# Two-block vision mixer on one core: experts' outputs scattered plainly to two rows a token, and norms by tile statistics with fp32 transposes

## The chip, the core and the metric

One core of a Trainium2 chip runs the whole program in one launch. The metric is the device time in microseconds (us) of that launch. The engines are TensorE (PE, matmuls; PEld is its weight load), VectorE (DVE), ScalarE (ACT), GpSimd (POOL) and SyncE (SP, which only issues transfers here). They run their own instruction streams and wait for each other by semaphores.

## What is computed

The input is an image batch of (2, 32, 32, 64), that is 2048 tokens of 64 channels. Four layers follow, each as `x = x + layer(norm(x))`, where norm takes each token's mean and variance over its 64 channels.

```python
x = x + attention(_ln_c(x))    # 8x8 windows, 8 heads, scores normed over keys, no softmax
t = t + ffn0(_ln_t(t))         # 8 experts, all computed for each token, two gated ones kept
x = x + spectral(_ln_c(x))     # rfft, Legendre transform, mixing of channels, and back
t = t + ffn1(_ln_t(t))         # 8 gated experts (silu(h1) * h3) @ w2, top two of a token
def _ln_c(v, eps=1e-06):
    m = jnp.mean(v, axis=-1, keepdims=True)
    s = jnp.var(v, axis=-1, keepdims=True)
    return (v - m) / jnp.sqrt(s + eps)
```

In the last layer `out = sum over the two picked experts of gate * y`, so each token gets exactly two contributions.

## The kernel before

The residual `X` stays in SBUF as 128 partitions x 16 tiles x 64 channels of fp32 (token 16p + j is in partition p, tile j). All instructions are written by hand, engine by engine, in the order in which they run; semaphores tie them together. Matmuls take fp32 values as a high and a low fp16 half (`hi`, and `lo = value - hi`).

**A norm** (L = 0 to 3, one ahead of each layer) goes over four groups of four tiles. DVE centres a group (`centre`: L1075 sum, L1076 mean, L1077 subtract into `xc`), ACT squares it (L785), DVE sums the squares (L1083), ACT takes the root (L789), DVE inverts and scales (L1086, L1088). ACT then writes the high half of two copies of each row to `xrow` (L794), DVE the low half (L1092). PE transposes both halves as fp16 (L413, eight 128x128 transposes a group), and ACT copies the high columns out of PSUM, DVE the low ones at the same time (L276, L283 in norm 0, L287 or L290 in the others). In norm 0 the columns go out in two orders. What reads them is: in norm 0 the attention's first matmuls (L445), in norm 1 and 3 the logits (L612), in norm 2 the Fourier matmuls (L625). `xrow` of norm 3 is also what the last layer gathers from: SP stores it to `rows_x` in DRAM (L395).

**The last layer (ffn1)** sorts the 4096 token-expert pairs into NBLK = 39 blocks of 128 rows, each block of one expert, the rest padded. DVE works the picks out, PE multiplies one-hot maps (L707), and DVE reads from them for each slot the row (`row_i`, L1361) and the gate. Then for each block b:

- POOL gathers its 128 rows from `rows_x` by an indirect transfer (L1038), six blocks ahead. Gather b+4 waits for the transposes of block b+1 (`tp_rdy`).
- PE transposes the block (L724, two each), multiplies by w1 and w3 in two halves (L739, twelve matmuls each), and by w2 (L751, L752). The order is: transposes of b+1, first half of b, outputs of b-2, second half of b, outputs of b-1.
- ACT takes silu (L952) and the high half (L937), DVE the product with the other branch (L1395) and the low half (L1378). A half's matmuls wait for the product of the same half of the block before (`gg_rdy`), since they write the PSUM bank it reads.
- ACT and DVE scale the result by the gate (L945, L1382) into one of four buffers `ys`.
- POOL adds the 128 rows to DRAM by an indirect transfer with accumulation (L1049), even blocks into `out`, odd ones into `sum_odd`. It waits for the scatter two blocks before. Both arrays have been filled ahead (`out` with X, L393; `sum_odd` with zeros, L391).

After the last block POOL adds `sum_odd` to `out` in one accumulating transfer (L1053).

Gathers and scatters alternate on POOL's one queue: gather b+6, then scatter b.

Of the kernel before, what the change touches and what calls it, by code (L numbers as in the profile page):

```python
# [27 lines left out]
ALU = mybir.AluOpType  # L28
# [22 lines left out]
def build(nc, inp, out):  # L51
    ctx = ExitStack()
    with ctx:
# [20 lines left out]
        xc = at(20 * K, 1024).rearrange("p (j c) -> p j c", c=C)  # L74
        sq = at(24 * K, 1024).rearrange("p (j c) -> p j c", c=C)
# [93 lines left out]
        pad_row = at(139 * K, NBLK)  # L169
        own_row = RT[:, 240:241]  # L170
# [13 lines left out]
        identf = sb("identf", [64, 64])  # L184
        scratch = sb("scratch", [P, 1])
        GH = sb("gateH", [P, 16], F16)
# [3 lines left out]
        bv2 = sb("bv2", [P, 256], F16)  # L190
# [7 lines left out]
        def bank(n, m=1):  # L198
# [6 lines left out]
        ln_xc, ln_sq, ln_xn, ln_hi, ln_lo, ln_tp, xs_hi, xs_lo = [sem(s) for s in (  # L205
            "ln_centred", "ln_squared", "ln_normed", "ln_hi", "ln_lo", "ln_transposed", "xs_hi", "xs_lo")]
# [12 lines left out]
        LD_SMALL = 13 * 16  # L219
# [17 lines left out]
        ld_rt, st_init, st_rows, gathered = sem("ld_routing"), sem("st_init"), sem("st_rows"), [sem(f"gathered{n}") for n in range(4)]  # L237
        added = [sem("added_even"), sem("added_odd")]
# [32 lines left out]
        def by_position(copy, g, s):  # L271

            src = bank(2 * g + s).bitcast(F16)[:, 0:BANK].rearrange("p (j b v) -> p j v b", j=4, v=8)
            dst = (XH, XL)[s].rearrange("p (u v h b) -> p u v h b", u=8, v=8, h=2)
            u0 = 4 * (g % 2)
            return copy(dst[:, u0:u0 + 4, :, g // 2, :], src)  # L276

        def columns(copy, L, g, s):

            src = bank((2 * g if L == 0 else 2 * (g % 2)) + s).bitcast(F16)[:, 0:BANK]  # L280
            if L == 0:
                for y in range(2):
                    ins = copy(windowed((XHw, XLw)[s], g, 0, y), src.rearrange("p (j b v) -> p j b v", j=4, v=8))  # L283
                return ins
            dst = (XH, XL)[s][:, g * BANK:(g + 1) * BANK]
            if L != 2:
                return copy(dst, src)  # L287

            for b in range(2):
                ins = copy(dst.rearrange("p (j o b t) -> p j o b t", j=4, o=2, b=2)[:, :, :, b, :],  # L290
                           src.rearrange("p (j b o t) -> p j b o t", j=4, b=2, o=2)[:, :, b, :, :])
            return ins
# [1240 lines left out]
```

## Time and profile before

| | |
|---|---|
| median of 3 runs | 514.73 us (512.6 to 516.25) |
| the profiled execution | 515.78 us, its span 514.0 us |
| granted TensorE clock over the span | 0.844 |
| PE, DVE, ACT, POOL busy | 67%, 69%, 49%, 35% |
| attention, from the first instruction | 0 to 191 us |
| ffn0 with norm 1 | 192 to 262 us |
| spectral layer with norm 2 | 262 to 318 us |
| norm 3, routing and its maps | 318 to 358 us |
| the 39 blocks of ffn1 | 358 to 498 us |
| closing transfers | 498 to 514 us |

The span runs from the first to the last instruction; 1.8 us of the execution lie outside it. A timeline row gives start, length, engine, line, operation, output and inputs, count, and in brackets how long the engine sat idle before and what ended that.

### The profile page before, as it was taken

To read this page: it belongs to the slowest core of one execution; us is meant where nothing else is said; L and a number is where in the kernel's file an instruction comes from. 1 tells how busy PE (TensorE), PEld (TensorE's weight loads), DVE (VectorE), ACT (ScalarE), POOL (GpSimd) and SP (SyncE) were. 2 spreads that over 40 slices of the span, in tenths; PEclk is the share of its full clock that TensorE was granted. 3 is DMA by queue.
4 is the path that set the end of the run, shared out by engine and by line. 5 is a ranking of instruction groups with operands and counts; after the bars stand their busy time and mean duration, and the time that the engine had idled before them with its cause. 6 is when DMAs were issued, how large, how long until landed. Compare 5 with 4: busy or idle time off the path is not lost.

```text
span 514.0 us, 14478 instructions
## 1 busy us (share of the span) xinstructions
PE 346.1 (67%) x5707; PEld 272.8 (53%) x5707; DVE 355.8 (69%) x681; ACT 252.6 (49%) x492; POOL 179.8 (35%) x122
## 2 busy tenths in 40 slices
PE   0349879769979633899817675305788888787850
PEld 0328765348866232688716673303566656565640
DVE  6988868889868758568993314794477767776750
ACT  3757843366813316677545422610356655655540
POOL 8100000110000120355792004000477777777761
PEclk9979989879989875699955697555799999999975
DMA  5000000000084704255000061200122222222222
GB/s 165 0 2 4 3 3 3 0 3 4 3 305 175 302 4 140 62 132 151 26 0 2 4 262 55 84 0 0 37 26 33 27 31 31 28 32 29 28 14 43
DMA packets 14354, 28.94 MB, mean 56 GB/s; under 512 B 8324, under 2 KB 8966, under 8 KB 12872
## 3 DMA queue, kind: packets, MB, share of 16 engines
q1 hardware_dynamic: 7288, 23.71, 13.4%
q0 software_dynamic: 7008, 4.36, 6.9%
q8 instruction: 48, 0.79, 0.6%
q14 instruction: 10, 0.08, 0.1%
HBM read 25.21 MB, written 4.03 MB: 57 GB/s over the span
## 4 chain that ended last, share of the span: by engine, by line
PE 41%; DVE 16%; issue 6%; ACT 4%; DMA 1%; POOL 1%; another core or an unknown queue 1%; ACTq 0%; DVEq 0%
PE ps L739 13%; PE ps L599 5%; PE ps L751 4%; PE ps L584 3%; DVE arena L1395 2%; PE ps L650 2%; DVE arena L1092 2%; ACT arena L952 2%; PE ps L663 2%; PE ps L518 1%; PE ps L707 1%; DVE arena L1180 1%; PE ps L413 1%; PE ps L683 1%; PE ps L724 1%
## 5 line engine op out<-in xcount | busy, mean ns | idle before, releaser
L739 PE MATMUL ps<-arena 128*128 128x128 f16 x936 | 76.0, 229 | 20.0 <-DVE arena L1395 13.2
L952 ACT ACTIVATE arena<-ps 128x384 f32<-128x384 f32 x78 | 38.2, 490 | 82.5 <-PE ps L739 78.6
L739 PEld LDWEIGHTS ps<-arena 128*128 x936 | 55.8, 100 | 36.1 <-issue 29.8
L1395 DVE TENSOR_TENSOR arena<-ps,arena 128x384 f32<-128x384 f32 x78 | 43.4, 556 | 36.6 <-ACT arena L952 28.3
L1006 POOL TENSOR_TENSOR arena<-arena 128x512 f16<-128x512 f32 x8 | 9.3, 1157 | 160.3 <-ACT arena L868 160.3
L1038 POOL DMA_INDIRECT arena<-rows_x,arena x39 | 39.4, 1010 | 51.2 <-DVE arena L1361 38.6
L413 PE MATMUL ps<-ident,arena 128*128 128x128 f16 x128 | 15.0, 310 | 53.9 <-DVE arena L1092 52.3
L1378 DVE TENSOR_TENSOR arena<-arena 128x384 f16<-128x384 f32 x78 | 42.9, 550 | 0.3
L413 PEld LDWEIGHTS ps<-ident,arena 128*128 128x128 f16 x128 | 13.0, 143 | 55.6 <-DVE arena L1092 36.9
L1017 POOL TENSOR_TENSOR arena<-arena 64x768 f16<-64x768 f32 x16 | 26.3, 1643 | 39.2 <-ACT arena L873 39.2
L751 PE MATMUL ps<-arena 128*128 x234 | 38.3, 229 | 2.0 <-DVE arena L1382 1.6
L937 ACT CAST arena<-arena 128x384 f16<-128x384 f32 x78 | 39.5, 507 | 0.1
L599 PEld LDWEIGHTS ps<-arena 128*128 128x128 f32 x256 | 36.1, 196 | 5.0 <-issue 0.3
L1049 POOL DMA_INDIRECT out<-arena x20 | 32.9, 1643 | 14.9 <-DVE arena L1382 10.4
L752 PE MATMUL ps<-arena 128*128 x234 | 35.6, 195 | 0.0
L1049 POOL DMA_INDIRECT sum_odd<-arena x19 | 30.9, 1629 | 12.5 <-DVE arena L1382 6.8
L599 PE MATMUL ps<-arena 128*128 128x64 f32 x256 | 33.9, 270 | 0.0
L1148 DVE SCALAR_TENSOR_TENSOR arena<-ps,bprep,arena 32x512 f16<-32x512 f32 x32 | 23.9, 747 | 7.2 <-ACT arena L830 6.8
L1180 DVE RECIPROCAL arena<-arena 128x512 f32<-128x512 f32 x8 | 26.8, 3348 | 2.5 <-ACT arena L851 2.5
L751 PEld LDWEIGHTS ps<-arena 128*128 128x128 f16 x234 | 22.7, 97 | 10.6 <-issue 4.0
L473 PEld LDWEIGHTS ps<-arena 128*128 128x128 f16 x768 | 21.7, 98 | 12.3 <-DVE arena L1144 9.7
L830 ACT ACTIVATE arena<-ps,bprep 32x512 f16<-32x512 f32 x32 | 21.7, 678 | 12.3 <-PE ps L451 12.0
(207 smaller groups left out, 972.8 us busy)
## 6 DMA issues: line engine op xcount, KB each, us to landing
arena<-in_wc SPq DMA_DIRECT2D x8, 1024.0 KB, 10.2
arena<-in_w SPq DMA_DIRECT2D x16, 384.0 KB, 3.3
arena<-in_w SPq DMA_DIRECT2D x1, 1536.0 KB, 6.1
arena<-in_numbers SPq DMA_DIRECT2D x1, 1024.0 KB, 8.9
rows_x<-arena SPq DMA_DIRECT2D x1, 1024.0 KB, 3.9
arena<-in_wprep SPq DMA_DIRECT2D x1, 640.0 KB, 4.8
arena<-rows_x,arena POOLq DMA_INDIRECT x39
sum_odd<-in_zeros SPq DMA_DIRECT2D x1, 544.0 KB, 8.7
```

The source lines that it names most:

```text
L413: mm = pe.transpose(dst[:, j * P:(j + 1) * P], xrow[:, 4 * g + j, s, :], ident[:])
L599: mm = pe.matmul(o[:, e * C:(e + 1) * C], g32[it % 4][:, jt * P:(jt + 1) * P], W2g[:, e * C:(e + 1) * C], start=False, stop=(e == 7))
L739: mm = pe.matmul(bank(2 * w + half)[:, c * P:(c + 1) * P], wt.rearrange("p a n -> p (a n)"), xb[b % 2][:, i * P:(i + 1) * P], start=(i == ...
L751: pe.matmul(o[:, 0:2 * C], fh[n][:, cs], wt, start=(half == 0 and c == 0), stop=False)
L752: mm = pe.matmul(o[:, 0:C], fl[n][:, cs], wt[:, 0:C], start=False, stop=(half == 1 and c == 2))
L937: act.copy(fh[2 * odd + half], f32[half]).then_inc(gg_hi, 1)
L952: act.activation(s32[half], bank(half)[:, 0:HALF], ACT.Silu).then_inc(s_rdy, 1)
L1038: pool.indirect_dma_start(xg[b % 4], None, rows_x, bass.IndirectOffsetOnAxis(ap=row_i[:, b:b + 1], axis=0)).then_inc(gathered[b % 4], 16)
L1049: pool.indirect_dma_start((out, sum_odd)[b % 2], bass.IndirectOffsetOnAxis(ap=row_i[:, b:b + 1], axis=0), ys[b % 4], None, compute_op=ALU. ...
L1180: dve.reciprocal(rsc[cg % 2], rsc[cg % 2]).then_inc(scale_rdy, 1)
L1378: dve.tensor_tensor(fl[n], f32[half], fh[n], ALU.subtract).then_inc(gg_lo, 1)
L1395: dve.tensor_tensor(f32[half], bank(2 + half)[:, 0:HALF], s32[half], ALU.mult).then_inc(gg_rdy, 1)
```

## The change

**Norms.** DVE measures each tile by one BN_STATS instruction (count, mean and scaled variance of the even and of the odd elements), and six small instructions make mean and variance of eight tiles. ACT takes two roots, DVE two reciprocals. DVE then writes three groups of normed rows straight as fp32, twice side by side (`XN`, twelve TENSOR_SCALAR of one tile), ACT the fourth group (four ACTIVATE with scale and bias). PE transposes the fp32 rows with an fp32 identity (`ident32`, made by ACT from the fp16 one): four transposes a group in place of eight. ACT takes the high half from PSUM in fp32, and DVE then the low half (`lo = src - hi`), so that DVE waits for ACT where it went beside it. The rows for the gather are only made in norm 3: ACT writes the high half after the columns (`ln_hi`), POOL the low half (`rows_lo`). In ffn0 the three groups that are centred early are measured early.

**Scatter.** The routing map carries a sign for a token's second expert. DVE makes two lists of rows: `row_i` for the gather, and `row2_i` for the scatter, which names one row of `shares` for each slot (first share, second share, or for padding a row of the block's own). POOL scatters each block without accumulation and waits only for `ys_rdy`. Nothing is filled ahead: the stores to `out` and `sum_odd` are gone. After the last block SP loads both shares in two halves (four transfers), DVE adds them and X, and SP stores `out` in two halves.

```diff
+            def measure(tiles):
+                for j in tiles:
+                    ins = dve.bn_stats(stats[:, j, :], X[:, j, :])
+                ins.then_inc(ln_st, 1)
...
+            def norm(L, measured=0):
...
+                for g in range(NG - 1):
+                    for j in range(4 * g, 4 * g + 4):
+                        ins = dve.tensor_scalar(XN[L][:, j, :, :], X[:, j, :].unsqueeze(1).broadcast_to([P, 2, C]),
+                                                mu[:, j:j + 1], dev[:, j:j + 1], ALU.subtract, ALU.mult)
+                    ins.then_inc(ln_xn, 1)
...
             def columns_lo(L):
...
                 for g in range(NG):
-                    dve.wait_ge(ln_tp, NG * L + g + 1)
-                    columns(dve.tensor_copy, L, g, 1).then_inc(xs_lo, 1)
+                    dve.wait_ge(xs_hi, NG * L + g + 1)
+                    for hi, lo, src in columns(L, g):
+                        ins = dve.tensor_tensor(lo, src, hi, ALU.subtract)
+                    ins.then_inc(xs_lo, 1)
...
-                    for s in range(2):
-                        dst = bank((2 * g if L == 0 else 2 * (g % 2)) + s).bitcast(F16)
-                        for j in range(4):
-                            mm = pe.transpose(dst[:, j * P:(j + 1) * P], xrow[:, 4 * g + j, s, :], ident[:])
+                    for j in range(4):
+                        mm = pe.transpose(bank(g)[:, j * P:(j + 1) * P],
+                                          XN[L][:, 4 * g + j, :, :].rearrange("p n c -> p (n c)"), ident32[:])
...
+            for g in range(NG):
+                rows_lo(g)
...
-                if b >= 2:
-                    pool.wait_ge(added[b % 2], 16 * (b // 2))
-                pool.indirect_dma_start((out, sum_odd)[b % 2], bass.IndirectOffsetOnAxis(ap=row_i[:, b:b + 1], axis=0),
-                                        ys[b % 4], None, compute_op=ALU.add).then_inc(added[b % 2], 16)
-            for n in range(2):
-                pool.wait_ge(added[n], 16 * ((NBLK + 1 - n) // 2))
-            pool.dma_start(out[P:, :], sum_odd[P:, :], accum_op=ALU.add, max_dma_last_dim=4096).then_inc(st_out, 16)
+                if b == 0:
+                    pool.wait_ge(row2_rdy, 1)
+                pool.indirect_dma_start(shares, bass.IndirectOffsetOnAxis(ap=row2_i[:, b:b + 1], axis=0),
+                                        ys[b % 4], None).then_inc(scattered[b % 4], 16)
...
+            for h in range(2):
+                for k in range(2):
+                    r0 = k * (P + NTOK) + P
+                    sp.dma_start(Y12[k][:, 8 * h:8 * h + 8, :],
+                                 shares[r0:r0 + NTOK, :].rearrange("(p j) c -> p j c", p=P)[:, 8 * h:8 * h + 8, :]
+                                 ).then_inc(sums_ld[h], 16)
...
+                def sum_up():
+                    for h in range(2):
+                        js = slice(8 * h, 8 * h + 8)
+                        dve.wait_ge(sums_ld[h], 32)
+                        dve.tensor_tensor(Y12[0][:, js, :], Y12[0][:, js, :], Y12[1][:, js, :], ALU.add).then_inc(y_sum, 1)
+                        dve.wait_ge(y_sum, h + 1)
+                        dve.tensor_tensor(X[:, js, :], X[:, js, :], Y12[0][:, js, :], ALU.add).then_inc(sum_rdy, 1)
```

DVE's stream in norm 1 before (`mu`, `var`, `dev` are a tile's sum or mean, variance and root; the four groups repeat what stands once here):

```order
L1075 TENSOR_REDUCE mu<-arena 128x4
L1076 TENSOR_SCALAR mu<-mu 128x4
L1077 TENSOR_TENSOR arena<-arena,mu 128x256
L1083 TENSOR_REDUCE var<-arena 128x4 x4
L1086 RECIPROCAL dev<-dev 128x4
...
L1092 TENSOR_TENSOR arena<-arena 128x4x128 x4
L287 COPY arena<-ps 128x512 x4
L1206 TENSOR_TENSOR arena<-ps,small 128x128
```

The same place after:

```order
L1095 BN_STATS stats<-arena 128x6 x8
L1103 TENSOR_TENSOR parts<-stats 128x8
...
L1122 SCALAR_TENSOR_TENSOR shift<-mu,dev 128x4
L1125 TENSOR_SCALAR arena<-arena,mu,dev 128x128 x12
L1138 TENSOR_TENSOR arena<-ps,arena 128x512 x4
```

The four writes of low rows (L1092) have gone from between the scaling and the transposes, and the four copies out of PSUM (L287) are subtractions.

POOL's stream from its last preparation to the first scatters, before:

```order
L1023 TENSOR_SCALAR arena<-arena,small 128x32x32 x4
L1027 TENSOR_TENSOR arena<-arena 128x48x64
L1038 DMA arena<-rows_x,arena 128x256 x7
L1049 DMA out<-arena 2176x64
L1038 DMA arena<-rows_x,arena 128x256
L1049 DMA sum_odd<-arena 2176x64
```

After:

```order
L1046 TENSOR_SCALAR arena<-arena,small 128x32x32 x4
L1056 TENSOR_TENSOR arena<-arena 128x48x64
L1051 TENSOR_TENSOR arena<-arena 128x4x128 x4
L1068 DMA arena<-rows_x,arena 128x256 x7
L1079 DMA shares<-arena 9472x64
```

The four subtractions of `rows_lo` stand new ahead of the gathers, and every scatter names one array. The order of gathers and scatters is the same, and the closing transfer has left POOL's stream.

SP's last transfers after the change, which before ended with the store of `rows_x`:

```order
L393 DMA rows_x<-in_zeros 16x2048
L395 DMA rows_x<-arena 128x4096
L403 DMA arena<-shares 128x512 x4
L409 DMA out<-arena 128x512 x2
```

## Rows read from the trace of the kernel before

**Rows 1.** The page: busy us (share) xcount; a group's busy us, mean ns

```profile
PE 346.1 (67%) x5707; PEld 272.8 (53%) x5707; DVE 355.8 (69%) x681; ACT 252.6 (49%) x492; POOL 179.8 (35%) x122
...
L1006 POOL TENSOR_TENSOR arena<-arena 128x512 f16<-128x512 f32 x8 | 9.3, 1157 | 160.3 <-ACT arena L868 160.3
```

**Rows 2.** The loop of blocks: POOL's timeline over two blocks

```profile
387.65 1.59 POOL L1049 DMA_INDIRECT out<-arena  x1 [0.54 <-DVE arena L1382]
...
390.84 1.76 POOL L1049 DMA_INDIRECT sum_odd<-arena  x1 [0.31 <-issue]
...
394.43 1.59 POOL L1049 DMA_INDIRECT out<-arena  x1 [0.54 <-DVE arena L1382]
```

**Rows 3.** Both kinds of indirect transfer, by line: ns min/median/max

```profile
L1049 POOL DMA_INDIRECT out<-arena x20: 1552/1590/1799, 374.0 to 500.1; - x20
L1038 POOL DMA_INDIRECT arena<-rows_x,arena x39: 942/989/1315, 358.4 to 482.3; - x39
```

**Rows 4.** PE's transposes in the loop: block 3, 6 and 38

```profile
369.50 0.27 PE L724 MATMUL ps<-ident,arena 128*128 128x128 f16 x2
377.96 0.27 PE L724 MATMUL ps<-ident,arena 128*128 128x128 f16 x2
488.05 0.40 PE L724 MATMUL ps<-ident,arena 128*128 128x128 f16 x2
```

**Rows 5.** The loop's timeline, the second half of one block

```profile
389.60 0.95 PE L739 MATMUL ps<-arena 128*128 128x128 f16 x12
392.39 0.49 ACT L952 ACTIVATE arena<-ps 128x384 f32<-128x384 f32 x1 [2.00 <-PE ps L739]
```

**Rows 6.** Norms 1, 2, 3, first sum to first reader: stretch, busy (x) by engine, PEclk

```profile
192.20:205.28 13.08, 3.75 (x32) 3.25 (x32) 11.13 (x33) 7.40 (x17) 0.00 (x0) 0.54 0.45 140
262.13:273.17 11.04, 3.93 (x32) 3.16 (x33) 9.46 (x27) 6.42 (x18) 10.70 (x4) 0.50 0.00 0
317.92:332.31 14.39, 3.76 (x33) 3.26 (x33) 12.45 (x33) 7.41 (x17) 1.88 (x1) 0.55 0.26 107
```

**Rows 7.** Timeline of norm 1: DVE's low rows, PE's fp16 transposes

```profile
199.65 2.49 DVE L1092 TENSOR_TENSOR arena<-arena 128x512 f16<-128x512 f32 x4
202.75 1.86 PE L413 MATMUL ps<-ident,arena 128*128 128x128 f16 x16 [0.47 <-DVE arena L287]
```

**Rows 8.** Timeline: prices of like instructions, small, out of PSUM, fp32

```profile
309.71 1.21 PE L670 MATMUL ps<-identf,arena 64*128 64x64 f32 x16 [1.10 <-DVE arena L1300]
342.73 0.23 DVE L1330 TENSOR_TENSOR arena<-arena 128x64 f32<-128x64 f32 x1
317.20 0.69 DVE L1305 TENSOR_TENSOR arena<-arena,ps 128x512 f32<-128x512 f32 x1 [1.75 <-PE ps L683]
```

**Rows 9.** Timeline: DVE beside POOL in norms 0 and 3; L1077 by line

```profile
8.75 2.60 POOL L995 TENSOR_TENSOR WP<-arena,WP 64x1280 f16<-64x1280 f32 x1
8.77 2.86 DVE L1077 TENSOR_TENSOR arena<-arena,mu 128x256 f32<-128x256 f32 x1
318.37 1.45 DVE L1076 TENSOR_SCALAR mu<-mu 128x4 f32<-128x4 f32 x1
L1077 DVE TENSOR_TENSOR arena<-arena,mu x16: 424/426/2861, 7.8 to 322.8; 128x256 f32<-128x256 f32 x16
```

**Rows 10.** Timeline: DVE's next task after norm 0

```profile
27.74 1.09 DVE L1109 TENSOR_TENSOR arena<-arena 128x900 f16<-128x900 f32 x1 [2.03 <-ACT arena L811]
```

**Rows 11.** The end: timeline of the last result and the transfers after it

```profile
497.56 0.28 DVE L1382 SCALAR_TENSOR_TENSOR arena<-ps,arena 128x64 f32<-128x64 f32 x1 [1.48 <-ACT arena L945]
...
504.30 0.94 POOL L1053 DMA_DIRECT2D out<-sum_odd  x1 [2.66 <-issue]
```

**Rows 12.** Transfers by line: KB each, us from issue to landing

```profile
out<-sum_odd POOLq DMA_DIRECT2D x1, 512.0 KB, 5.4
out<-arena SPq DMA_DIRECT2D x1, 512.0 KB, 2.7
arena<-in_pctt SPq DMA_DIRECT2D x1, 256.0 KB, 3.5
```

More of the change, by code:

```diff
@@ L169, in build @@
         pad_row = at(139 * K, NBLK)
+        row_f, second = at(139 * K + 256, NBLK), at(139 * K + 512, NBLK)
+        row2_i = at(139 * K + 768, NBLK).bitcast(I32)
+        own_block, is_pad = [at(105 * K + 256 * n, NBLK) for n in range(2)]
+        Y12 = [at((148 + 4 * k) * K, 1024).rearrange("p (j c) -> p j c", c=C) for k in range(2)]
         own_row = RT[:, 240:241]
@@ L352, in _ @@
                              (wff.rearrange("p g c -> p (g c)"), "wfin"), (sel[:], "sel"), (bv2f, "bv"),
[L353 removed]
+                             (small[:], "small"), (FW[:], "dft")):
                 sp.dma_start(dst, inp[src]).then_inc(ld_small, 16)
@@ L806, in _ @@
             act.wait_ge(ld_small, LD_SMALL)
+            act.copy(ident32[:], ident[:]).then_inc(id_rdy, 1)
+            act.wait_ge(ld_x, 16)
             norm(0, 8)
@@ L1024, in _, with rows_lo @@
             ins.then_inc(pri_rdy, 1)
+            def rows_lo(g):
+                pool.wait_ge(ln_hi, g + 1)
+                pool.tensor_tensor(xrow[:, 4 * g:4 * g + 4, 1, :],
+                                   XN[3][:, 4 * g:4 * g + 4, :, :].rearrange("p j n c -> p j (n c)"),
+                                   xrow[:, 4 * g:4 * g + 4, 0, :], ALU.subtract).then_inc(ln_lo, 1)
             pool.wait_ge(w2_hi, 1)
             pool.tensor_tensor(W2lo, w2v, W2hi, ALU.subtract).then_inc(w2_rdy, 1)
+            for g in range(NG):
+                rows_lo(g)
             pool.wait_ge(row_rdy, 1)
             pool.wait_ge(st_rows, 32)
-            pool.wait_ge(st_init, 48)
             def gather(b):
@@ new lines, in _, with moments @@
+            measure.n = 0
+            def moments(js):
+                even, odd, both = [parts[:, n, js] for n in range(3)]
+                dve.tensor_tensor(even, stats[:, js, 1], stats[:, js, 4], ALU.add)
+                dve.tensor_tensor(odd, stats[:, js, 1], stats[:, js, 4], ALU.subtract)
+                link(dve.tensor_tensor(both, stats[:, js, 2], stats[:, js, 5], ALU.add))
+                dve.tensor_scalar(mu[:, js], even, 0.5, None, ALU.mult)
+                link(dve.tensor_tensor(odd, odd, odd, ALU.mult))
+                dve.scalar_tensor_tensor(var[:, js], odd, float(C // 4), both, ALU.mult, ALU.add).then_inc(ln_var, 1)
@@ new lines, in norm @@
+            def norm(L, measured=0):
+                halves = [slice(0, 8), slice(8, 16)]
+                for h in range(2):
+                    todo = [j for j in range(8 * h, 8 * h + 8) if j >= measured]
+                    if todo:
+                        measure(todo)
+                    moments(halves[h])
+                for h in range(2):
+                    js = halves[h]
+                    dve.wait_ge(ln_dev, 2 * L + h + 1)
+                    link(dve.reciprocal(dev[:, js], dev[:, js]))
+                g3 = slice(NT - 4, NT)
+                dve.scalar_tensor_tensor(shift[:, g3], mu[:, g3], -1.0, dev[:, g3], ALU.mult, ALU.mult).then_inc(ln_shift, 1)
+                for g in range(NG - 1):
[3 more added lines that the diff above has]
+                    ins.then_inc(ln_xn, 1)
```

180 lines of the change are left out of this document (88 added, 92 removed).

## The prediction

> **What bounds the kernel now.** Read the engines' busy time first [rows 1]: no engine is busy over 69% of the span, so the program is a chain through several engines and each stretch has to be read by itself. Two kinds of stretch are touched. The first are the four norms, in which PE has nothing to do but transposes: norm 1 takes 13.08 us from its first sum to the logits, with PE busy 3.75 of them and DVE 11.13 [rows 6]. DVE and ACT hand small pieces to each other there, and all of it is on the path.
>
> The second is the loop of 39 blocks. Take PE's transposes as its clock hand [rows 4]. From block 3 to block 6, three blocks, pass 8.46 us, 2.82 us each; POOL issues no transfer in most of that time. From block 6 to block 38, 32 blocks, pass 110.1 us, 3.44 us each. So something that starts at block 6 costs 0.62 us a block, 20 us in all. POOL's timeline says what is new: from scatter to the scatter two blocks on are 6.78 us, 3.39 a block, and POOL is never idle longer than 0.54, of which 0.30 stands before every transfer, waited for or not [rows 2]. A gather takes 0.99, a scatter 1.59 at the median and up to 1.80 [rows 3]. POOL's queue is full in the loop, although the page gives POOL only 35%.
>
> It is not the whole story. PE never waits for a gather in these rows. Where the pace is lost is seen on ACT [rows 5]: a half's twelve matmuls are issued from 389.60 to 390.55, and the silu on them starts at 392.39, with ACT idle for 2.00 us. PE's signal seems to arrive nearly 2 us late, and what lies over that time is POOL's scatter, 390.84 to 392.60 [rows 2]. So the full queue on POOL and the late signal fall together. Either POOL sets the pace, or its long scatters hold PE's signal; the trace doesn't tell which, and both get better with a shorter scatter.
>
> **The loop.** Removed are the accumulation and the wait for the scatter before. What a plain indirect scatter of 128 rows costs POOL isn't in the trace. The nearest rows are the gather, 0.99 (plain, indirect, other direction), and the scatter with accumulation, 1.59 (same direction) [rows 3]. The direct accumulating transfer at the end takes 0.94 [rows 11], so accumulation alone is no proof of a dear issue, nor is an index list, since the gather has one. I take 0.99, because the gather is the plain form and merges its rows, and keep 1.59 as the other end. POOL then needs 0.30 + 0.99 + 0.30 + 0.99 = 2.58 us a block, under the 2.82 of the blocks without scatters. The next limit is PE with its chain through ACT and DVE: 2.82 a block at the least. If signals still come late now and then, it is more; I take 3.0. That is 32 x (3.44 - 3.0) = 14 us. The ends are 32 x (3.44 - 2.82) = 20 us and nothing, if the scatter stays at 1.59.
>
> **The end.** The last result is there at 497.84 and the span ends at 514.0: 16.2 us, with the last scatter at 500.1 [rows 3], the accumulating transfer at 504.30, its landing 5.4 later at 509.7 [rows 11, 12], and 4.3 us in which no engine has a row. After the change: scatter at +0.3, landed at about +2.8 (an estimate: before, at most 4.2 lie between its start and that of the transfer that waits for it). Then four loads of 256 KB, issued 0.45 apart; a load of that size takes 3.5 [rows 12], so the halves are there at about +6.8 and +7.8. Two additions of 128x512 at 0.69 [rows 8] each half: +9.3. A store of half of what took 2.7 [rows 12] : +12. If the quiet 4.3 us belong to POOL, which now is done early, they go beside the rest and the end is 12.4, a gain of 3.8; if they follow the last transfer whoever issues it, it is 16.5, a loss of 0.3. I take 3.8.
>
> **Norm 1, step by step.** Statistics: 16 instructions of 64 elements. One of 64 elements that is waited for takes 0.23 [rows 8]; back to back, 512 elements take 0.62 (the four L1092 in 2.49 [rows 7]), so 64 elements want at least 0.08. Between 1.3 and 3.7 for 16, I take 2.4. Twelve small ones for the moments, some linked: 1.7. Roots, reciprocals, `shift`: 0.8. Together 4.9, and the first group of `XN` follows at 5.6. Then PE: sixteen fp32 transposes. The row for fp32 transposes is L670, sixteen of 64 columns in 1.21, 0.076 each [rows 8]; I read it as a price at full clock, since PE is in the midst of work there. The norm runs at a granted clock of 0.54 [rows 6], about the lower level of 1.2 GHz, with PE idle for long ahead of it; twice the columns at half the clock make 0.30 each, 4.8 us for sixteen. If most of the 0.076 is a fixed part they cost what fp16 ones do, 1.86 / 16 = 0.12 [rows 7], 1.9 us. The last group then needs ACT's copy, 0.58 (384 elements took 0.49 [rows 5]), and DVE's subtraction out of PSUM, 0.69 [rows 8], now one after the other. That gives 5.6 + 4.8 + 1.4 = 11.8, or, with quick transposes, DVE as the limit: 4.9 + 2.2 for `XN` + 4 x 0.69 + 0.3 = 10.2. Before it was 13.1: a gain of 1.3 to 2.9, I take 2.0. Where the wait for `L1092` goes, the fp32 transposes are late next.
>
> On that price the Trainium skill (TensorE: Matmul & The Clock Gate, its table of terms) says that trn2's matmuls have a transpose mode that is 4 times faster for FP32. By that rule the sixteen would cost 1.9 and the gain would be the upper end; the row of L670 has the rate of neither one pass nor four, so it settles nothing.
>
> **Norm 2** took 11.04, with three groups centred ahead [rows 6]. Moments twice, four statistics and the rest: 3.1, then as above: 3.8 + 4.8 + 1.4 = 10.0, or 8.5. Gain 1.0 to 2.5, I take 1.5.
>
> **Norm 3** took 14.39 [rows 6] and starts beside a subtraction of POOL's that ends at 319.8, as does a small DVE instruction that took 1.45 there [rows 6, 9]. After: the first statistics fit ahead of 319.8, then 3.8 to the first group, at 6.4; 12.6, or 10.7. Gain 1.8 to 3.7. Against it stand POOL's four new subtractions `rows_lo`, 1.16 each [rows 1], in the time of the routing's small DVE instructions, most of which read two operands in SBUF. Such a DVE instruction took 2.86, where its median is 0.43, beside a POOL subtraction of 2.60 [rows 9]. At worst DVE loses 3.5 of the 4.6 us, at best nothing; I take 1.3 and book 1.3 for norm 3 as a whole, between -1.7 and 3.7. The Trainium skill (SBUF — State Buffer, its section on ports with the practical consequences) has this as a rule: a DVE instruction with two SBUF inputs contends with a GpSimd instruction that reads SBUF. The trace agrees with the 2.86; the rule also speaks against moving `rows_lo` to POOL.
>
> **Norm 0.** DVE's next task after it starts at 27.74 [rows 10]. Two stretches in which DVE is blocked beside POOL remain: the first L1077 comes only at 7.8, and the second takes until 11.6, a little past POOL's 11.35 [rows 9]. Then 0.7 of moments, 1.0 of roots and reciprocals and 0.7 for a group: transposes at 13.9, at full clock 0.6 a group. ACT has four copies of 0.58 and eight of 0.5 and ends at 20.9; DVE's last eight subtractions trail it and end at 23.3. Gain 4.4, between 3 and 5.5.
>
> **Small terms.** `row_rdy` comes after five instructions in place of two: 0.6 more ahead of the first gather; the list for the scatter is made while that gather flies (POOL to PE some 3 us), so it costs nothing; if the first block came at once it would be 1.3. The stores ahead that go away lay beside other work. `rows_x` is stored later but has 20 us of routing over it. Early statistics in ffn0 lie beside PE.
>
> **Sum.** Norms 4.4 + 2.0 + 1.5 + 1.3 = 9.2; lists -0.6; loop 14; end 3.8: 26.4 us off the profiled execution's 515.78, 489.4. That execution is 1.05 over the median of the three runs, so I forecast 488.3, rounded to **488**.
>
> **Rivals.**
> The scatter stays dear (chance 0.25). If the direction, not the accumulation, makes 1.59, POOL's 3.39 a block stand and only the wait for the earlier scatter goes, which is 0.54 minus 0.30 in two blocks, 4 us at most. For it: the only scatter in the trace costs 1.59. Against it: the 0.94 of the direct accumulating transfer doesn't explain it either way. Time: 514.7 - 12.4 (norms, lists, end) - 2 = 500.
>
> The late signals vanish (0.2). If only long scatters hold them, the loop runs at 2.82 for all blocks: 20 us. With it the norms' middle: 514.7 - 32 = 482. For it: blocks 3 to 6 ran so. Against: those blocks also had fewer gathers beside them.
>
> The change does half of what it says in the norms (0.1): fp32 transposes at 0.30 or worse and blocked DVE writes; the norms give 3.4 in place of 9.2, with the loop at 3.0: 494.
>
> Slower (0.04): the plain scatter costs POOL more than the accumulating one, since each row goes into a large array by an index list of its own. POOL is already full, so each 0.1 us on a scatter is 3.3 us in the loop of 33 such blocks. The norms and the end give 12.4; break-even is at 1.59 + 0.38, about 1.97 us a scatter, and slower by over 1% starts at 2.1. At 2.3 it is 526. Only the 1.80 at the top of rows 3 points that way.
>
> **How the numbers follow.** The forecast, 488, with a loop near 3.0 and a scatter near 1.0, has 0.41; the five cases sum to 1. The range that holds 8 in 10 takes in 482 less some for a good norm, and 500 plus some for the norms' lower end: 477 to 503. This kernel's runs differ by 0.7% from each other, so 1% is about what a measurement tells from no change. Faster by over 1% is under 509.6: all cases but the last and a dear scatter with poor norms, 0.93. Within 1%: 0.04. Slower by over 1%: 0.03.
>
> **What would show it.** In the profile after: the plain scatter's row near 1.0 us; PE's transposes 2.8 to 3.1 apart from block 6 on; the idle times of 2.00 before silu shorter or rarer; POOL with idle time in the loop. Norm 1 from first statistics to logits near 11 us, with the fp32 transposes 0.12 to 0.30 each; POOL's four subtractions with longer DVE rows beside them. An end of some 12 us after the last result. The forecast is wrong if the scatter stays at 1.6, if late signals stay as they are with a POOL that idles (then POOL's queue was no cause), or if the close of the program costs its 4.3 us anyway.

## The result: slower by 4.1%

| | before | after |
|---|---|---|
| median of 10 runs | 515.79 us (512.60 to 518.21) | 537.39 us (532.03 to 539.24) |
| ratio | 1 | 1.0409 (95%: 1.0374 to 1.0445) |
| span of the profiled execution | 514.0 | 536.0 |
| granted clock over the span | 0.844 | 0.796 |
| first gather to last scatter (the loop) | 141.7 | 168.4 |
| granted clock in the loop | 0.95 | 0.82 |

The forecast was 488 and its range ended at 503. The profile after shows at once that the scatter itself did what was forecast, where [rows 3] had 1.59. POOL's two transfers by line (ns min/median/max):

```profile
L1079 POOL DMA_INDIRECT shares<-arena x39: 967/982/997, 371.6 to 524.6; - x39
L1068 POOL DMA_INDIRECT arena<-rows_x,arena x39: 948/979/1180, 356.2 to 508.0; - x39
```

Engines and the granted clock over 40 slices, from the page; the last 13 digits of PEclk are the loop, with the granted clock mostly at 0.7 and 0.8 of full speed, where nine of them had 0.9 or more before:

```profile
PE 359.4 (67%) x5643; PEld 288.5 (54%) x5643; DVE 353.9 (66%) x755; ACT 246.1 (46%) x473; POOL 157.1 (29%) x125
PEclk9779989889898666999556975558888777788895
```

POOL's timeline of the loop after the change, which answers to [rows 2]. It no longer alternates evenly. Four transfers stand in a chain, 0.30 to 0.44 apart (457.62 to 462.60), then POOL waits 4.2 us for DVE's result:

```profile
453.50 0.98 POOL L1079 DMA_INDIRECT shares<-arena  x1 [4.21 <-DVE arena L1427]
454.79 1.05 POOL L1068 DMA_INDIRECT arena<-rows_x,arena  x1 [0.31 <-issue]
457.62 0.98 POOL L1079 DMA_INDIRECT shares<-arena  x1 [1.78 <-DVE arena L1427]
458.90 0.98 POOL L1068 DMA_INDIRECT arena<-rows_x,arena  x1 [0.30 <-issue]
460.33 0.99 POOL L1079 DMA_INDIRECT shares<-arena  x1 [0.44 <-issue]
461.62 0.98 POOL L1068 DMA_INDIRECT arena<-rows_x,arena  x1 [0.30 <-issue]
466.81 0.98 POOL L1079 DMA_INDIRECT shares<-arena  x1 [4.22 <-DVE arena L1427]
```

ACT in the same stretch. It is the engine that waits for PE's signal, as in [rows 5], but now for 4.37 in place of 2.00 (the trace names the releaser "remote"; by the code it is the end of L751):

```profile
458.90 0.32 ACT L966 ACTIVATE arena<-ps,arena 128x64 f32<-128x64 f32 x1
463.58 0.49 ACT L973 ACTIVATE arena<-ps 128x384 f32<-128x384 f32 x1 [4.37 <-remote]
```

PE at that time. It issues eleven matmuls in a row from 459.83, and from 461.19 to 463.42 only seven, singly or in small groups some 0.7 us apart:

```profile
459.83 0.85 PE L751 MATMUL ps<-arena 128*128 128x128 f16 x11
461.19 0.22 PE L751 MATMUL ps<-arena 128*128 128x128 f16 x1 [0.51 <-issue]
...
461.95 0.22 PE L763 MATMUL ps<-arena 128*128 x1 [0.46 <-issue]
...
462.71 0.22 PE L763 MATMUL ps<-arena 128*128 x1 [0.52 <-issue]
463.42 0.19 PE L764 MATMUL ps<-arena 128*128 x1 [0.49 <-issue]
```

The trace also keeps the times at which semaphores change. Beside the transfers' packets they read as follows (the signal is PE's, at the end of a group of matmuls):

```
458.90 gather issued          459.26 first half's matmuls end their issue (hh_rdy)
460.33 scatter issued         459.77 outputs' matmuls (yy_used)
460.59 that gather's packets  461.19 second half's matmuls (hh_rdy)
461.62 gather issued
463.30 that gather's packets start
463.48 hh_rdy seen (+4.22), 463.56 yy_used (+3.79), 463.68 hh_rdy (+2.49)
```

These three signals arrive at one time, 0.2 to 0.4 us after the packets of the last gather start. Two earlier ones, of 458.13 and 458.22, came at 460.45 and 461.22, the second near no transfer's packets, so not every release fits the packets. Of PE's 195 signals in the loop 52 or 53 came over 2 us late, 26 or 27 of them over 3 us (before: 10, and none). ACT, which waits for them, sat idle for over 3 us ten times (before: never). Three windows of the loop, with busy time (and count) of PE, PEld, DVE, ACT, POOL and then PEclk:

```profile
450.40:457.20 6.80, 5.42 (x56) 5.42 (x56) 4.56 (x11) 3.97 (x11) 2.04 (x2) 0.50 0.05 14
457.20:464.00 6.80, 4.40 (x62) 3.23 (x59) 2.86 (x8) 2.31 (x7) 3.92 (x4) 1.00 0.12 31
464.00:470.90 6.90, 5.78 (x60) 5.79 (x61) 4.89 (x12) 4.06 (x12) 2.05 (x2) 0.51 0.05 14
```

The middle one contains the stall. After it the granted clock is at the lower level, 1.2 GHz, for 6.9 us, in which PE is busy for 5.78 and issues 60 matmuls; then the clock is back, PE runs ahead, POOL's transfers crowd, and the next stall comes, 13.3 us after the one before. A stretch at the lower level follows each of the ten stalls.

All three windows are slow, the one at full clock too. Before, two windows of this length held 76 matmuls each, and the whole middle of the loop 1335 in 119.5 us, 11.2 a us:

```profile
400.00:406.80 6.80, 5.71 (x76) 4.34 (x76) 4.85 (x13) 3.93 (x12) 5.41 (x5) 1.00 0.28 32
367.20:486.70 119.50, 99.39 (x1335) 76.04 (x1335) 86.22 (x210) 69.72 (x178) 87.89 (x66) 1.00 0.24 29
```

Counted in the same way over all stretches from 365.1 to 515.2, the loop after the change passes 980 matmuls in 102.2 us at full clock (9.6 a us) and 420 in 47.9 us at the lower level (8.8 a us). At the pace of before these would be 87.5 and 37.6 us. So of some 25 us lost, 15 lie in the stretches at full clock, where the stalls are, and 10 in those at the lower clock.

### The profile page after: what moved, and what is told of

Same layout as the page of the kernel before. It is cut to its first block, busy times and chain, and to the rows that moved or that the text cites. A ratio compares the mean times of both kernels' runs of the same rounds, so it can differ in the third digit from the quotient of the medians.

```text
span 536.0 us, 14352 instructions
## 1 busy us (share of the span) xinstructions
PE 359.4 (67%) x5643; PEld 288.5 (54%) x5643; DVE 353.9 (66%) x755; ACT 246.1 (46%) x473; POOL 157.1 (29%) x125
## 4 chain that ended last, share of the span: by engine, by line
PE 34%; DVE 15%; another core or an unknown queue 9%; issue 7%; ACT 6%; DMA 2%; POOL 1%; ACTq 0%; DVEq 0%; SPq 0%; POOLq 0%
PE ps L751 9%; PE ps L611 5%; PE ps L596 3%; PE ps L425 2%; PE ps L662 2%; DVE arena L1440 2%; ACT arena L973 2%; PE ps L763 2%; PE ps L675 1%; DVE arena L1125 1%; PE ps L530 1%; PE ps L719 1%; DVE arena L1216 1%; PE ps L695 1%
## 5 line engine op out<-in xcount | busy, mean ns | idle before, releaser
L751 PE MATMUL ps<-arena 128*128 128x128 f16 x936 | 86.4, 253 | 34.5 <-DVE arena L1440 31.0
L751 PEld LDWEIGHTS ps<-arena 128*128 x936 | 68.5, 114 | 45.2 <-issue 41.1
L1079 POOL DMA_INDIRECT shares<-arena x39 | 38.3, 983 | 79.4 <-DVE arena L1427 74.6
L425 PE MATMUL ps<-ident,arena 128*128 128x128 f32 x64 | 15.8, 422 | 43.1 <-DVE arena L1125 43.1
L763 PE MATMUL ps<-arena 128*128 x234 | 40.0, 245 | 3.3 <-DVE arena L1427 1.6
L764 PE MATMUL ps<-arena 128*128 x234 | 36.7, 210 | 3.2 <-issue 3.1
L425 PEld LDWEIGHTS ps<-ident,arena 128*128 128x128 f32 x64 | 11.8, 217 | 46.4 <-DVE arena L1125 32.5
L763 PEld LDWEIGHTS ps<-arena 128*128 128x128 f16 x234 | 25.7, 111 | 9.7 <-issue 6.1
L914 ACT ACTIVATE arena<-ps,small 128x512 f32<-128x512 f32 x32 | 21.9, 688 | 12.5 <-PE ps L596 12.4
L764 PEld LDWEIGHTS ps<-arena 128*128 128x128 f16 x234 | 25.1, 109 | 3.1 <-issue 3.1
```

Of the source, the lines that this page charges most:

```text
L425: mm = pe.transpose(bank(g)[:, j * P:(j + 1) * P], XN[L][:, 4 * g + j, :, :].rearrange("p n c -> p (n c)"), ident32[:])
L751: mm = pe.matmul(bank(2 * w + half)[:, c * P:(c + 1) * P], wt.rearrange("p a n -> p (a n)"), xb[b % 2][:, i * P:(i + 1) * P], start=(i == ...
L763: pe.matmul(o[:, 0:2 * C], fh[n][:, cs], wt, start=(half == 0 and c == 0), stop=False)
L764: mm = pe.matmul(o[:, 0:C], fl[n][:, cs], wt[:, 0:C], start=False, stop=(half == 1 and c == 2))
L1079: pool.indirect_dma_start(shares, bass.IndirectOffsetOnAxis(ap=row2_i[:, b:b + 1], axis=0), ys[b % 4], None).then_inc(scattered[b % 4], 16)
```

## The experiments

"Loop" is the time from the first gather to the last transfer of POOL, "clock" its granted clock, and "late" the number of PE's 195 signals that came over 2 us late in the profiled execution, counted from the start of a group's last matmul; the figure behind the stroke counts those over 3 us. The trace lacks the time of up to 23 of the 195 (e9; 4 after the change). PE's signals come in the order of its matmuls, so such a signal lies between its neighbours; where that leaves both answers open, a range is given. "Stalls" is how often ACT sat idle for over 3 us, from 10 us after the first gather on.

| run | us | ratio (95%) | loop | clock | late | stalls |
|---|---|---|---|---|---|---|
| before | 514 to 516 | | 141.7 | 0.95 | 10 / 0 | 0 |
| after | 537.39 | 1.0409 (1.0374 to 1.0445) | 168.4 | 0.82 | 52-53 / 26-27 | 10 |
| e1_old_scatter | 512.77 | 0.9936 (0.9900 to 0.9972) | 140.2 | 0.96 | 3 / 0 | 0 |
| e2_plain_in_before | 542.24 | 1.0542 (1.0453 to 1.0632) | 169.6 | 0.81 | 49-53 / 26-28 | 11 |
| e3_wait_kept | 538.01 | 1.0441 (1.0363 to 1.0518) | 170.0 | 0.80 | 51-55 / 22-23 | 10 |
| e4_no_gathers | 489.96 | 0.9524 (0.9448 to 0.9599) | 122.7 | 0.96 | 0 / 0 | 0 |
| e5_no_scatters | 488.92 | 0.9505 (0.9468 to 0.9543) | (107.8) | 0.93 | 8-10 / 4-5 | 1 |
| e6_pool_filler | 511.27 | 0.9937 (0.9894 to 0.9980) | 144.1 | 0.94 | 8-10 / 6 | 1 |
| e7_half_the_gathers | 514.91 | 1.0000 (0.9969 to 1.0030) | 149.7 | 0.91 | 23-26 / 0 | 0 |
| e8_old_scatter_new_end | 508.69 | 0.9873 (0.9829 to 0.9918) | 140.8 | 0.95 | 2-3 / 0-1 | 0 |
| e9_filler_between | 508.92 | 0.9878 (0.9835 to 0.9921) | 140.8 | 0.92 | 11-19 / 0-1 | 0 |
| e10_half_filler | 511.08 | 0.9885 (0.9847 to 0.9923) | 140.6 | 0.94 | 32-47 / 2 | 1 |
| e11_small_gaps | 532.51 | 1.0346 (1.0288 to 1.0404) | 165.7 | 0.84 | 55 / 20 | 10 |
| e12_mended | 501.18 | 0.9733 (0.9694 to 0.9772) | 140.0 | 0.94 | 0 / 0 | 0 |
| e13_plain_mended | 505.82 | 0.9807 (0.9759 to 0.9856) | 144.9 | 0.94 | 16-26 / 1-5 | 1 |

**Whose fault is it?** The old scatter in the new kernel:

```diff
+                if b >= 2:
+                    pool.wait_ge(added[b % 2], 16 * (b // 2))
+                pool.indirect_dma_start((out, sum_odd)[b % 2], bass.IndirectOffsetOnAxis(ap=row_i[:, b:b + 1], axis=0),
+                                        ys[b % 4], None, compute_op=ALU.add).then_inc(added[b % 2], 16)
-                pool.indirect_dma_start(shares, bass.IndirectOffsetOnAxis(ap=row2_i[:, b:b + 1], axis=0),
-                                        ys[b % 4], None).then_inc(scattered[b % 4], 16)
```

> The changed kernel with the accumulating scatter, its fills, its waits and the old end put back; norms and lists stay new. Theory A (POOL's dear scatter had paced the loop; with the plain one PE runs in bursts, its signals are then held for some 4 us and its clock falls to half, which costs 26.7 us from the first gather to the last scatter): the loop is back at some 142 us, and the time is near 514, since up to the first gather the changed kernel is only 2.2 us ahead. Theory B (the new norms or lists, not the scatter, disturb the loop): the loop stays near 168 us and the time above 535.

512.77: Theory B falls, the loop is back. One edit in the kernel before gives the opposite:

```diff
-                                        ys[b % 4], None, compute_op=ALU.add).then_inc(added[b % 2], 16)
+                                        ys[b % 4], None).then_inc(added[b % 2], 16)
```

> The kernel before with one thing dropped, the accumulation in the scatter; it still waits for the scatter two blocks before, writes to out and sum_odd and has the old norms and end. What it leaves out: of shares that meet in one row only the last stays. Theory A: the scatter's issue falls to 1.0 us and the loop slows all the same, to 160 to 170 us, a time of 530 to 545. Theory C (the missing wait, or the new array of 9472 rows, does the harm, not the cheap scatter): the loop is at or under 142 us, a time of 500 to 515.

542.24. Nothing but the plain form is new in it, and the loop slows by 28 us, with the same pattern (11 stalls). Its scatter by line:

```profile
L1049 POOL DMA_INDIRECT out<-arena x20: 971/988/997, 371.6 to 525.6; - x20
```

The wait and the new array have no part in it, as the third run shows from the other side:

```diff
+                if b >= 2:
+                    pool.wait_ge(scattered[(b - 2) % 4], 16 * ((b - 2) // 4 + 1))
```

> The changed kernel with the wait put back by which a scatter stays behind the landing of the one two blocks before. Theory A: this wait is met by then and the time stays within 1% of the changed kernel's 537. Theory C, by which the missing wait does the harm: the loop returns to some 142 us and the time to about 510.

538.01, the changed kernel's time. The wait wasn't always met by then, against what I had written: POOL's timeline has a scatter that comes only 0.75 us after the gather ahead of it, released by a scatter's landing. It makes no difference to the time.

One reading is common to these three and to the table: the four profiles whose loop is 24 to 28 us longer than before are the four with 10 or 11 stalls, and no other run has more than one.

**What holds PE's signals?** Leaving out the gathers after the fourth (PE then waits for the first four alone):

```diff
-                if b + 6 < NBLK:
-                    gather(b + 6)
```

> The changed kernel with only the first four gathers; later blocks compute on the rows that lie there (left out: 35 gathers; values of later blocks are not the reference's). Theory A with gathers as what holds PE's signals: no signal is held after block 4, the clock stays at full, a block takes 2.6 to 2.9 us, the loop about 110 us and the time about 480. If scatters hold the signals as well or alone, holds remain after each scatter and the time is above 500.

489.96, and no signal over 2 us late. From the first to the last transpose, 38 blocks, are 109.2 us, 2.87 each:

```profile
L736 PE MATMUL ps<-ident,arena x78: 216/217/314, 355.7 to 464.9; 128*128 128x128 f16 x78
```

That would have pointed at gathers alone. The opposite run leaves out the scatters past block 3:

```diff
+                if b >= 4:
+                    continue
                 pool.wait_ge(ys_rdy, b + 1)
```

> The changed kernel with scatters for the first four blocks alone; every gather stays (left out: 35 scatters; the sum at the end reads zeros in place of the shares). If gathers alone hold PE's signals: holds remain one for one with gathers, the loop is over 3.2 us a block and the time above 500. If it takes a gather queued right behind or ahead of a scatter: no holds, 2.8 to 2.9 us a block, near the 490 of the kernel without gathers.

488.92 (its last transfer is a gather, so its loop figure covers fewer blocks). Gathers alone hold next to nothing either: all its signals over 2 us late lie ahead of 385, where the four scatters still stand beside gathers. In e4 and e5 each later transfer of POOL stands by itself, some 1.9 us of idle time ahead of it. So either it takes both kinds together, or it takes transfers that follow each other at once, or more of them than one a block; these two runs don't separate the three. e5:

```profile
401.80 0.95 POOL L1069 DMA_INDIRECT arena<-rows_x,arena  x1 [1.90 <-PE ps L736]
404.68 0.95 POOL L1069 DMA_INDIRECT arena<-rows_x,arena  x1 [1.93 <-PE ps L736]
```

Half of the gathers (every odd block without one):

```diff
-                if b + 6 < NBLK:
+                if b + 6 < NBLK and b % 2 == 0:
```

> The changed kernel with every second gather past the fourth block left out (odd blocks compute on old rows; values are not the reference's). If each gather has its price, the loop lies midway between 168 us with all and 123 us with four of them, at 145, a time near 513. If it is the chain of back-to-back transfers that does it, such chains are gone and the time is within 1% of the 490 without gathers.

514.91, the middle, as a price of each would have it; but its chains weren't gone, against what I had written. Three transfers still follow each other, and then POOL waits 4.18:

```profile
400.75 0.97 POOL L1079 DMA_INDIRECT shares<-arena  x1 [3.80 <-DVE arena L1427]
402.03 1.00 POOL L1068 DMA_INDIRECT arena<-rows_x,arena  x1 [0.30 <-issue]
403.37 0.98 POOL L1079 DMA_INDIRECT shares<-arena  x1 [0.34 <-issue]
408.53 0.97 POOL L1079 DMA_INDIRECT shares<-arena  x1 [4.18 <-DVE arena L1427]
```

That wait is no stall of the other engines (no signal over 3 us late, ACT never idle for 3 us); POOL has only three transfers in two blocks. So this run tells the two readings apart less well than intended.

**Is it POOL's pace?** More work for POOL, of no use, ahead of each plain scatter:

```diff
+                pool.memset(at(120 * K, 512, F16), 0.0).then_inc(filled, 1)
                 pool.indirect_dma_start(shares, bass.IndirectOffsetOnAxis(ap=row2_i[:, b:b + 1], axis=0),
```

> The changed kernel with a POOL memset of 128x512 fp16, some 0.55 us and otherwise useless, ahead of each plain scatter, so that a block costs POOL about as much as with the accumulating one. Theory A, in the form that the time POOL takes paces PE: the clock stays at full through the loop, which is back at 140 to 150 us, and the time is 507 to 520, faster than the changed kernel by over 3% although POOL does more. Theory D (it is the kind of the transfer that matters: 128 packets of 256 bytes against 16 of 2048 leave PE's signals free sooner): the loop stays near 168 us or grows, 537 or more.

511.27: added work makes the changed kernel 4.9% faster (4.5% by the two ratios, each to its own runs of the kernel before). The kind of the transfer (Theory D) falls. One pair of blocks of it:

```profile
400.65 0.98 POOL L1069 DMA_INDIRECT arena<-rows_x,arena  x1 [0.30 <-issue]
402.10 0.52 POOL L1082 MEMSET arena<- 128x512 f16 x1 [0.48 <-issue]
402.79 0.99 POOL L1083 DMA_INDIRECT shares<-arena  x1 [0.16 <-POOL arena L1082]
404.09 0.98 POOL L1069 DMA_INDIRECT arena<-rows_x,arena  x1 [0.30 <-issue]
405.48 0.52 POOL L1082 MEMSET arena<- 128x512 f16 x1 [0.41 <-issue]
406.16 0.99 POOL L1083 DMA_INDIRECT shares<-arena  x1 [0.16 <-POOL arena L1082]
407.46 0.98 POOL L1069 DMA_INDIRECT arena<-rows_x,arena  x1 [0.30 <-issue]
```

3.4 us a block, and the window of these two blocks has a clock of 1.00. In it the semaphore times show one hold a block: PE's signals of 401.30 and 404.70 are seen at 402.32 and 405.76, within 0.02 us of the start of the gather's packets (402.34, 405.77). The memset moved between the scatter and the gather:

```diff
                 if b + 6 < NBLK:
+                    fill(512)
                     gather(b + 6)
```

> The changed kernel with the useless POOL memset of 128x512 fp16 (0.52 us) between a scatter and the gather behind it, and none ahead of the scatter. If what counts is that a second transfer starts 0.3 us behind another (then PE's signals are held until its packets go), the wider gap of some 1.0 us thins the holds out: fewer signals held over 2 us than the 27 of the run with the memset ahead of the scatter, and a time under its 511. If the gap doesn't matter and only the sum of POOL's time does: 511 again, within 1%.

508.92, 0.5% under e6, but with 11 to 19 late signals against 8 to 10, so not fewer. The gather's successor, a scatter, still starts 0.30 behind it here. The distance between scatter and gather is no cure by itself. With half the memset:

```diff
+                fill(256)
                 pool.indirect_dma_start(shares, bass.IndirectOffsetOnAxis(ap=row2_i[:, b:b + 1], axis=0),
```

> The memset ahead of each plain scatter at half its size, 128x256 fp16, some 0.3 us. By a pace that POOL's time sets step by step: between the 537 without it and the 511 with the full one, near 524. By a threshold between two patterns (steady at full clock, or bursts with a halved clock): close to one of the two, 508 to 512 or 535 to 539.

511.08, nearer to a threshold than to a slope: nine of ten runs lie between 505.3 and 518.2, one at 530.2. Its profile has 32 to 47 signals over 2 us late, but only two over 3 us and one stall; POOL's transfers alternate evenly, and the loop takes 140.6. So the 27 us don't go with how many signals are over 2 us late; they go with the stalls. POOL also has time to spare in it, 0.5 us in each block of 3.3:

```profile
416.59 0.99 POOL L1087 DMA_INDIRECT shares<-arena  x1 [0.16 <-POOL arena L1069]
417.89 1.00 POOL L1075 DMA_INDIRECT arena<-rows_x,arena  x1 [0.31 <-issue]
419.42 0.31 POOL L1069 MEMSET arena<- 128x256 f16 x1 [0.53 <-DVE arena L1435]
```

The last of this kind:

```diff
+                    fill(64)
                     gather(b + 6)
...
+                fill(64)
                 pool.indirect_dma_start(shares, bass.IndirectOffsetOnAxis(ap=row2_i[:, b:b + 1], axis=0),
```

> A memset of 128x64 fp16 ahead of every gather in the loop and of every scatter, so that no transfer follows another by less than some 0.5 us; POOL then spends about 3.1 us a block. If gaps this wide end the holds: a loop of some 125 to 130 us and a time of 495 to 500. If they only add to POOL's time: like the other fillers, 508 to 515. If neither: 530 or more.

532.51, and my premise failed. The 0.15 to 0.17 us of a memset this small fit into the 0.30 that stand between two transfers anyway; the gaps became 0.33 to 0.35, POOL spent some 2.65 us a block, and the bursts stayed, with ten stalls.

**Better versions.** The new end with the old scatter:

```diff
-            pool.dma_start(out[P:, :], sum_odd[P:, :], accum_op=ALU.add, max_dma_last_dim=4096).then_inc(st_out, 16)
+            for h in range(2):
+                for k in range(2):
+                    sp.dma_start(Y12[k][:, 8 * h:8 * h + 8, :], view((out, sum_odd)[k])[:, 8 * h:8 * h + 8, :]
+                                 ).then_inc(sums_ld[h], 16)
...
+                        dve.tensor_tensor(Y12[0][:, js, :], Y12[0][:, js, :], Y12[1][:, js, :], ALU.add).then_inc(sum_rdy, 1)
```

> The new norms and lists and the new end (two halves by SP, added by DVE), with the accumulating scatter kept in the loop. The end took 14.0 us from the last scatter with the old closing transfer and 11.4 with the new one, so this is 2.6 us under the 512.8 of the run with the old end: 510, faster than the kernel before by 1.2%. If the close of the program costs its time whoever issues last, it is 512.8 again.

508.69, 4.1 under e1 (3.2 by the two ratios). To this, POOL's multiplications are kept out of norm 2, and `row_i` is made by its two old instructions:

```diff
             pool.wait_ge(ld_pc, 32)
+            pool.wait_ge(ln_xn, 3 * (NG - 1))
             for n in range(2):
                 for b in range(2):
```

> Built on the run with the accumulating scatter and the new end (508.7): POOL's four multiplications for the spectral layer wait until DVE has written norm 2's rows, beside which DVE's writes took 5.50 us in place of 3.16, and the list of rows is made by the two old instructions. Expected: 2.3 us less in norm 2 and 0.6 at the list, 506; if the delayed multiplications come to lie beside other DVE work, 508 to 509.

501.18, 2.7% faster than the kernel before. DVE's twelve writes of normed rows in norm 2:

```profile
261.56 3.16 DVE L1128 TENSOR_SCALAR arena<-arena,mu,dev 128x128 f32<-128x128 f32 x12
```

The last run has that wait too, on top of e9, with the plain scatter and both lists:

```diff
             pool.wait_ge(ld_pc, 32)
+            pool.wait_ge(ln_xn, 3 * (NG - 1))
```

> The change kept whole (plain scatter, both lists, new end, new norms), with two things added: the useless memset between a scatter and the gather behind it, which gave 508.9, and the wait that keeps POOL's four multiplications out of norm 2. Expected: 508.9 less 2.3, at 506 to 507, about the same as or up to 1% slower than the 501.2 of the mended run with the accumulating scatter, which has the shorter list as well. If the delayed multiplications were not what made that run 7.5 us faster than its forerunner, the time stays at 509.

505.82. First gathers were at 349.17 (e12) and 348.30 (e13), and at 354.3 in the mean of the eleven profiles with the new norms and without this wait: by these single profiles the wait is worth 5 to 6 us. But profiles with the same code ahead of the loop put the first gather anywhere from 352.15 to 356.17, and the medians say less: e9 and e13, which differ by the wait alone, are 3.1 apart, e8 and e12, with the short list as well (about 0.5 of it), 7.5. Expected were 2.3. Norm 2 itself gave 3.1 (12.8 to 9.7). So some 3 us are shown, and what e12 has beyond it isn't explained.

## Why the prediction was wrong

**Scatter's issue**: I took 0.99 and it is 0.98. The end: 12.4 forecast from the last result, 12.2 measured (523.85 to 536.0), a gain of 4.0 where I had 3.8, and e8 against e1 shows it alone at 4.1. The quiet 4.3 us at the close did belong to POOL's late transfer: from the last landing to the end of the span there are 4.3 in before and e1, and 0.4 after the change and in e8.

**The loop** is where it failed: 14 us of gain forecast, 26.7 lost. The step that failed is the sentence that both readings of the late signal "get better with a shorter scatter". I had the right observation, PE's signals late beside POOL's transfers, and the doubt which of queue and signal sets the pace. But I priced only the queue. My own sign for this came: late signals with a POOL that idles (29% busy, from 35%). What the runs show in its place:

- POOL's queue doesn't set the 3.4 us a block. With the plain scatter and the clock up (e6, e10) POOL waits 0.4 to 0.5 us ahead of its memset in each block, and the block still takes 3.3 to 3.4. With one kind of transfer only it takes 2.87 (e4) to 3.05 (e5, transposes from 355.8 to 471.7). So a shorter scatter had nothing to give here. That it is the late signals that do set it is read from ACT's waits, not tried by itself.
- The accumulating scatter kept POOL busy enough that transfers came evenly. With the cheap one PE gets ahead for some blocks, four transfers bunch up, signals are held for over 3 us, ACT waits for over 4 us, PE all but stops, and its clock falls. That the cheapness does it, e1, e2, e6 and e10 show from four sides.
- The loss goes with these stalls: 10 or 11 in each of after, e2, e3 and e11, at most one elsewhere, so some 2.5 us each. The lower clock that follows is the smaller part of it. Time at half clock in the loop is 15 us before and 59 after, and the 48 us counted above hold 10 of the 25 us lost, 0.2 for each. In e7 five stretches at the lower level come without one stall; counted as above they pass 184 matmuls in 17.1 us (10.8 a us), and the stretches between them 1173 in 112.6 (10.4). The other 15 us are lost at full clock.

Blocks 3 to 6 at 2.82, my measure for a loop without the scatter [rows 4], were blocks beside which POOL issued next to nothing. I named "fewer gathers beside them" as the argument against; that argument was right.

**The rival "slower"** had a chance of 0.04 and another mechanism, a dearer scatter, which didn't occur. No rival of mine had a cheaper scatter that makes the loop slower. What the profile offered for one was the even alternation of [rows 2], with a granted clock of 0.95 over the loop: something kept the two engines in step.

**Norms.** Busy time and clock of norms 1, 2 and 3 after the change, which answer to [rows 6]:

```profile
189.93:201.10 11.17, 4.02 (x16) 3.01 (x17) 9.83 (x48) 5.38 (x11) 0.00 (x0) 0.55 0.49 164
259.00:271.80 12.80, 4.20 (x17) 3.03 (x17) 11.47 (x39) 5.77 (x15) 10.05 (x4) 0.50 0.00 0
315.75:327.59 11.84, 4.03 (x17) 3.04 (x18) 10.57 (x49) 5.47 (x12) 2.15 (x2) 0.56 0.00 0
```

Norm 1: 1.9 gained, forecast 2.0. Norm 2: 1.8 lost, forecast 1.5 gained. The cause is in its rows, DVE's writes beside POOL's multiplications, where norm 3 had 3.16 for the same twelve; with POOL kept out of norm 2 (e12) they take 3.16 there too:

```profile
257.64 11.41 POOL L1046 TENSOR_SCALAR arena<-arena,small 128x1024 f32<-128x1024 f32 x4
262.66 5.50 DVE L1125 TENSOR_SCALAR arena<-arena,mu,dev 128x128 f32<-128x128 f32 x12
```

[Rows 6] already had POOL busy 10.70 of norm 2's 11.04; I weighed such a clash for norm 0 and 3 and not there. Norm 3: 2.6 gained, and 2.5 lost again in the routing behind it (logits to first gather 26.1 before, 28.6 after), where POOL's low rows stand beside DVE. With the longer list in it, forecast at 0.6 and measured at 0.55, norm 3 gave 0.6 for the 1.3 forecast.

```profile
327.31 4.59 POOL L1051 TENSOR_TENSOR arena<-arena 128x512 f16<-128x512 f32 x4 [9.69 <-ACT arena L820]
329.65 1.24 DVE L1253 TENSOR_TENSOR arena<-arena,m 128x128 f32<-128x128 f32 x1
```

(L1253 takes 0.29 a few us later.) Norm 0: the first matmul on its columns came 3.7 earlier, forecast 4.4, but attention ended only about 1 us earlier; two profiles of the same attention behind the old norm (before, e2) ended it 2.8 us apart, so this is not settled closely. The fp32 transposes start 0.21 us apart at a clock of 0.5, between my 0.12 and 0.30, and twice the 0.107 of the fp16 ones at the same clock (a group of four with the last one's full 0.42):

```profile
264.85 1.11 PE L425 MATMUL ps<-ident,arena 128*128 128x128 f32 x4 [13.55 <-DVE arena L1125]
```

Together the norms and lists gave 2 to 3 us ahead of the loop, not 8.6; with norm 2 mended the two profiles give 8 to 9 (first gathers at 348.3 and 349.2 against 357.2 in the mean of before and e2), give or take the spread named above.

**Still open.** Why PE's signals are held, and how a hold turns into a stall of 4 us, no run here shows; only that the holds go when one kind of transfer is left out, and that most are released as a gather's packets go. A run with both kinds in every block and wide gaps between all of them is missing, so closeness and number of transfers aren't told apart. The step from stall to lower clock is read from all ten periods of the loop and wasn't tried apart from the stall.

## What to carry to other kernels

A dear instruction on a full queue can be what keeps the other engines in step: before removing it, ask who runs ahead when it is cheap, and who waits how long when the work then bunches up. A lower clock beside a loss isn't yet its cause: count the work done in the stretches at either clock, and see in which of them the time goes. When a signal arrives late beside another engine's work and you can't tell the cause, price each cause by itself, the one in which nothing gets better and the one in which it gets worse too. And look through every stretch that new instructions enter for what the second engine on the shared way is doing there; the busy time stood in the row.

## What the runs showed of the hardware

- PE's completion signals came up to 4.3 us late beside POOL's indirect transfers when these followed each other within 0.3 to 0.5 us. With scatters alone, 1.9 us apart, none came over 2 us late (e4), and with gathers alone none past 385 (e5).
- In a loop of waits the lower TensorE clock cost little: 10.8 matmuls a us against 10.4 at full clock in e7, 8.8 against 9.6 after the change.
- After a last accumulating transfer from POOL had landed, 4.3 us passed to the end of the span; after stores by SP, 0.4.
- 0.52 us of useless POOL work a block changed 537 us into 511.
- Plain indirect scatter and gather of 128 rows both cost POOL 0.98 us; the accumulating scatter 1.59.
- A memset of 0.15 us between two transfers of POOL adds only 0.03 to 0.05 to the 0.30 between them.
- A DVE TENSOR_SCALAR with one tensor operand in SBUF, twelve in 3.16, took 5.50 beside a TENSOR_SCALAR of POOL's.
